# Folding the two masked halves of the softmax scores by a pairwise reduce, and loading lora_B through the sync engine

### Which function is being tuned?

```python
x = x + 0.5 * ffn(layernorm(x))
x = x + attn(layernorm(x))
x = x + 0.5 * ffn(layernorm(x))

def ffn(x):       # W_base 512x512, 8 experts of rank 16, top 2
    w = top-2 of softmax(x @ W_router.T), normalized to a sum of 1
    return x @ W_base.T + b + 2 * einsum(x, lora_A, lora_B, w)

def attn(x):      # 32 query heads, 8 key/value heads, head size 128
    q, k, v = rope(x @ wq), rope(x @ wk), x @ wv
    allowed = (j <= i) & (j > i - 128)
    p = softmax(where(allowed, q @ k.T / sqrt(128), min))
    return (p @ v) @ wo
```

### What does the change do?

The minimum of the two masked blocks was a two-operand instruction over SBUF, written over the first block. It becomes a reduce by minimum over one operand of 128x256 values, seen as 128 pairs whose members lie 128 elements apart, and it writes the last third of `prob`, from which the second exponential now reads. The four loads of lora_B are issued by SyncE, behind x and ahead of mask and rope, and no longer by ScalarE between W_base and the bias.

```diff
@@ sync
+            lbv = rot[:, 0, :].rearrange("p (c e r) -> p c e r", c=OUT // P, e=EXPERTS)
+            for c in range(OUT // P):
+                sp.dma_start(lbv[:, c, :, :], lora_b[:, c * P:(c + 1) * P, :].rearrange("e p r -> p e r")).then_inc(lbr_landed, 16)
             sp.dma_start(mask[:, :], mask_in).then_inc(tables_landed, 16)
             sp.dma_start(rope[:, :, :], rope_in).then_inc(tables_landed, 16)
@@ scalar
-            lbv = rot[:, 0, :].rearrange("p (c e r) -> p c e r", c=OUT // P, e=EXPERTS)
-            for c in range(OUT // P):
-                act.dma_start(lbv[:, c, :, :], lora_b[:, c * P:(c + 1) * P, :].rearrange("e p r -> p e r")).then_inc(lbr_landed, 16)
             act.dma_start(b_stage, b_base.rearrange("(a n) -> a n", a=1)).then_inc(b_landed, 16)
@@ scalar, softmax_exp
-                    last = nc.scalar.activation(prob[:, s % 2, lo:hi], sm[:, s % 2, lo:hi], ACT.Exp,
+                    src = prob[:, s % 2, 2 * P:3 * P] if i else sm[:, s % 2, 0:P]
+                    last = nc.scalar.activation(prob[:, s % 2, lo:hi], src, ACT.Exp,
@@ vector, softmax_min
-                nc.vector.tensor_tensor(sm[:, s % 2, P:2 * P], sm[:, s % 2, P:2 * P], sm[:, s % 2, 2 * P:3 * P],
-                                        ALU.min).then_inc(min_done, 1)
+                nc.vector.tensor_reduce(prob[:, s % 2, 2 * P:3 * P], sm[:, s % 2, P:3 * P].rearrange("p (a n) -> p n a", a=2),
+                                        axis=mybir.AxisListType.X, op=ALU.min).then_inc(min_done, 1)
```

### What did one profiled run look like?

The page is one execution under the profiler, slowest core; times in us unless marked ns, Lnnn a source line. Parts: engine busy times, 40 slices in busy tenths (PEclk is TensorE's granted clock), DMA queues, the critical chain, the costliest instruction groups (busy, mean ns, idle before and its releaser), DMA issues.

```text
span 776.5 us, 13949 instructions
## 1 busy us (share of the span) xinstructions
PE 731.0 (94%) x3692; PEld 606.8 (78%) x3692; DVE 643.7 (83%) x2060; ACT 411.2 (53%) x1122; POOL 392.9 (51%) x466
## 2 busy tenths in 40 slices
PE   5989878999899999999999999998999899988998
PEld 3878667888788877887788788887888788876876
DVE  3888879888888898878888888888878888898795
ACT  1333456655665566556565656565656655554311
POOL 0384537643764375537653665357634764462420
PEclk8899998999999999999999999999999999999999
DMA  9040002200210022001200120002100210020002
GB/s 298 1 177 14 1 0 69 69 1 1 68 56 14 0 68 54 14 0 54 68 14 0 30 80 24 0 5 90 41 0 0 73 49 0 2 109 0 1 29 82
DMA packets 25843, 32.13 MB, mean 41 GB/s; under 512 B 5833, under 2 KB 14281, under 8 KB 25298
## 3 DMA queue, kind: packets, MB, share of 16 engines
q1 hardware_dynamic: 21072, 30.43, 12.3%
q10 hardware_dynamic: 4738, 1.31, 0.8%
HBM read 27.54 MB, written 4.19 MB: 41 GB/s over the span
## 4 chain that ended last, share of the span: by engine, by line
PE 47%; DVE 31%; issue 10%; ACT 9%; ACTq 2%; DVEq 1%; POOL 0%
PE bank L1101 16%; PE bank L1159 12%; DVE sm L813 7%; PE bank L1144 5%; PE bank L1067 4%; ACT prob L549 4%; PE bank L1123 3%; DVE sm L806 3%; DVE rot L777 3%; DVE oT_lo L833 2%; DVE rot L786 2%; DVE pT_hi_lo L827 2%; DVE sm L805 2%; PE bank L1131 2%; ACTq L442 2%
## 5 line engine op out<-in xcount | busy, mean ns | idle before, releaser
L549 ACT ACTIVATE prob<-sm,nmax 128x128 f32<-128x128 f32 x256 | 101.1, 396 | 220.2 <-DVE sm L813 217.7
L365 POOL TENSOR_TENSOR swap<-swap,rope 128x512 f32<-128x512 f32 x80 | 104.9, 1311 | 151.2 <-ACT swap L523 151.2
L372 POOL TENSOR_SCALAR_AFFINE_SELECT pT_hi_lo<-pT_hi_lo 128x256 fp32r<-128x256 f32 x128 | 52.8, 413 | 145.8 <-DVE pT_hi_lo L827 145.0
L813 DVE TENSOR_TENSOR sm<-sm 128x128 f32<-128x128 f32 x128 | 112.1, 876 | 0.0
L523 ACT ACTIVATE swap<-bank 64x512 f32<-64x512 f32 x160 | 95.1, 594 | 9.5 <-PE bank L1101 6.7
L382 POOL TENSOR_TENSOR q_lo<-rot,q_hi 128x512 fp32r<-128x512 f32 x64 | 82.6, 1291 | 7.6 <-ACT q_hi L531 7.6
L821 DVE TENSOR_SCALAR prob<-prob,rinv 128x128 f32<-128x128 f32 x256 | 78.9, 350 | 4.5
L1159 PE MATMUL bank<-wo_hi,oT_hi 128*128 128x512 f32 x256 | 75.1, 415 | 5.0 <-DVE x L840 4.6
L1101 PE MATMUL bank<-xnT_hi,wq_hi 128*128 128x512 f32 x256 | 73.0, 398 | 2.9 <-DVE v_lo L797 1.3
L1101 PE MATMUL bank<-xnT_lo,wq_hi 128*128 128x512 f32 x256 | 73.9, 391 | 0.0
L1101 PE MATMUL bank<-xnT_hi,wq_lo 128*128 128x512 f32 x256 | 72.3, 395 | 0.0
(11 more groups left out here) (148 smaller groups left out, 1724.1 us busy)
## 6 DMA issues: line engine op xcount, KB each, us to landing
raw<-in_L_attn_wq SPq DMA_DIRECT2D x32, 256.0 KB, 3.0
raw<-in_L_attn_wo SPq DMA_DIRECT2D x32, 256.0 KB, 2.7
x<-in_L_attn_x SPq DMA_DIRECT2D x4, 512.0 KB, 7.8
raw<-in_L_attn_wk SPq DMA_DIRECT2D x8, 256.0 KB, 2.6
raw<-in_L_attn_wv SPq DMA_DIRECT2D x8, 256.0 KB, 2.6
out<-x SPq DMA_DIRECT2D x8, 256.0 KB, 2.0
raw<-in_L_ffn_W_base ACTq DMA_DIRECT2D x4, 256.0 KB, 5.5
wb_keep_hi<-q_hi SPq DMA_DIRECT2D x1, 1024.0 KB, 5.0
```

What stands on the lines that cost most here:

```text
L365: nc.gpsimd.tensor_tensor(w, w, tab, ALU.mult).then_inc(t2_done, 1)
L549: last = nc.scalar.activation(prob[:, s % 2, lo:hi], sm[:, s % 2, lo:hi], ACT.Exp, bias=nmax[:, s % 2, i:i + 1], scale=-1.0, accum_out=rsu ...
L813: nc.vector.tensor_tensor(sm[:, s % 2, P:2 * P], sm[:, s % 2, P:2 * P], sm[:, s % 2, 2 * P:3 * P], ALU.min).then_inc(min_done, 1)
```

### How long did it take before?

| what | value |
|---|---|
| time, median of 3 (lowest, highest) | 777.33 us (776.9, 781.51) |
| profiled execution: its own time, its span | 778.18 us, 776.5 us |
| TensorE busy in the span | 731.0 us (94%) |
| VectorE busy | 643.7 us (83%) |
| ScalarE busy | 411.2 us (53%) |
| GpSimd busy | 392.9 us (51%) |
| chain of waits that ended last, by engine | PE 47%, DVE 31%, issue 10%, ACT 9%, ACTq 2% |
| of it, the fold of the masked halves (L813) | 7% |
| of it, the lora_B loads on ScalarE's queue (L442) | 2% |

### What was expected?

TensorE was taken to bound the attention loop nearly everywhere, with 29.9 us of waits as the ceiling. From 777.3 us, 16 for the loop and 7 for the start gave 754.3 us, range 743 to 766.

### What happened to the run time?

Run time went down by 4.1%.

| what | before | after |
|---|---|---|
| time, median (lowest, highest) | 777.51 us (776.9, 781.51) | 746.57 us (746.33, 747.5) |
| ratio, 95% interval | | 0.9594 [0.9561, 0.9627] |
| span of the profiled execution | 776.5 us | 744.6 us |

The account below looks back on a forecast made before the run.

Parts of the forecast that it names:

- What the reduce costs: In the attention loop's fold: the reduce over one operand of 256 elements takes 0.41 us, like the 256-element mask addition.
- Why it doesn't wait: In the loop's fold: the reduce is expected not to wait for GpSimd, as one-operand statistics over SBUF keep to 673 ns.
- VectorE's saving: In the attention loop: VectorE sheds about 0.46 us a slot over 128 slots, 59 us.
- How much reaches the end: In the loop: most of VectorE's 59 us becomes slack; of TensorE's 29.9 us of waits, 16 us go.
- The start: At the kernel's start: without lora_B's issues ScalarE is free when the first transposes end, so about 7 us go.
- The way to slower: In the loop: strided reduce takes 1.4 us, waits for GpSimd; VectorE gains 67 us; near 795 us; slower, chance 0.03.

### Why was the prediction right, and where it was mis-sized?

The cause of the gain is the fold of the masked halves. As a two-operand minimum over SBUF it was held by whatever GpSimd had under way and took 876 ns in the mean; as a reduce over one operand it is not held and takes 425 ns. That alone brings 22.9 us (777.61 to 754.70 us). The lora_B loads off ScalarE's queue alone bring 7.8 us (to 769.77 us); both together, 30.9 us. With the two-operand minimum kept and written to the new destination, beside the moved loads, the kernel took 769.75 us, so the other buffer brings nothing.

- **What the reduce costs.** The prediction priced it at 0.41 us after a 256-element mask addition, independent of GpSimd. It took between 419 and 435 ns in all 128 slots. The step held.
- **Why it doesn't wait.** The prediction argued from "one operand", by the statistics instruction, whose mean is 673 ns. In the trace of the kernel before, 8 of its 24 instructions overlapped a GpSimd addition or multiply by over 0.15 us and took 0.66 to 0.68 us all the same. For the reduce the step held: 90 of 128 had a two-operand GpSimd instruction under way and took no longer. As a rule for one operand it is too wide, so its ground was weaker than it looked. VectorE's scaling of the probabilities has one tensor operand too, and after the change two of them that take 0.48 us alone took 2.04 us beside GpSimd's weight splits. The two timelines of the kernel after, first VectorE, then GpSimd:

```profile
342.57 2.04 DVE L822 TENSOR_SCALAR prob<-prob,rinv 128x128 f32<-128x128 f32 x2
```

```profile
342.00 5.04 POOL L360 TENSOR_TENSOR wo_lo<-raw,wo_hi 128x512 fp32r<-128x512 f32 x4
```

  The reduce and the statistics go through, the two-operand minimum and the scaling do not. The Trainium skill, page "SBUF — State Buffer", section "SBUF: two separate sides", describes a port pair that VectorE and GpSimd take by an exclusive lock for a whole instruction, and counts as its users GpSimd's instructions and those of VectorE that have two SBUF inputs or run in a 2-port performance mode. The traces agree: the held folds end 0.15 us behind GpSimd's instruction, and when GpSimd's multiply and subtraction of 1.28 us were replaced by one-operand selects of 0.62 us, the two-operand fold beside them took 0.50 us (that kernel took 745.91 us with the old fold, GpSimd's busy time having fallen by 106 us). Which mode the scaling ran in no run here shows.
- **VectorE's saving.** Forecast 59 us over the 128 slots. The fold fell by 57.7 us (112.1 to 54.4), VectorE's busy time by 42.7 us (643.7 to 601.0); the rotary sum and the scaling grew by 11.7 us. 39 scalings were held by GpSimd after the change and 17 before.
- **How much reaches the end.** This is the term that was mis-sized: 16 us forecast, 22.9 us measured with the fold alone. The prediction took TensorE's busy time as fixed work and its 29.9 us of idle time as a ceiling, of which a little over half would go; for that share it gave no reason. But a matmul of 512 columns is shown as 0.39 us while the next can start 0.23 us after it, so up to 0.16 us of waiting between two starts appears as busy. Five groups of the loop, with 1,982 matmuls and a granted clock of 1.00 in both kernels, took 401.9 us before and 387.9 us after: 7.3 us less idle and 6.7 us less busy. A group became 2.8 us shorter, 1.5 of it idle time and 1.3 busy. Taken times 8 groups, an estimate, that is 11.7 us of idle time, less than the forecast 16, and 10.7 us of waiting that had been shown as busy. With the fold alone TensorE's busy time over the whole kernel fell by 11.1 us (731.0 to 719.9) with no matmul less. Idle time was no ceiling, and that two misses of the term partly cancelled was luck.
- **The start.** Moving lora_B's loads from ScalarE's queue to SyncE's was forecast at 7 us; it measured 7.8 us alone. ScalarE had issued lora_B for 11.94 us ahead of its first compute; on SyncE the issues took 8.42 us, and no engine waited for them or for a load behind them. TensorE's first product came 7.61 us sooner (19.63 to 12.02 us) and the transposes of the first LoRA product 8.04 us (31.22 to 23.18 us). The 0.4 us between the two may be the clock, which was not tested: its granted level was 0.50 (1.2 GHz) from 16 to 24 us, where TensorE idled until 19.63 us, and 1.00 (2.4 GHz) in the same stretch afterwards.
- **The way to slower.** The prediction's rival was a strided reduce that runs at 1.4 us, far below the mask addition's rate, and still waits for GpSimd, with the kernel near 795 us. Neither was seen: the reduce never took over 0.44 us.

The prediction's sum, 754.3 us, is 7.7 us above the measured 746.57 us: 6.9 from the loop's term and 0.8 from the start's.

What the fold's length is worth, all with the earlier start:

| fold in a slot | time |
|---|---|
| none (the first 128 keys left out for the second 128 tokens) | 741.81 us |
| one reduce, 0.42 us | 746.57 us |
| two-operand minimum, 0.29 or some 1.2 us, mean 0.876 us | 769.77 us |
| two reduces, 0.77 us | 773.77 us |

The first 0.42 us cost 4.8 us of time, and 26.4 us of VectorE's busy time (574.6 to 601.0), since without a fold the scaling was held more. From one reduce to two, 0.35 us more in every slot, cost 27.2 us of time and 39.6 us of busy time (601.0 to 640.6); part of it may be the clock, which was granted at 0.98 in four of six stretches of 80 us of the loop with two reduces, and at 1.00 with one. VectorE is nearly hidden up to the length of one reduce, and beyond it TensorE waits.

### What carries over to other kernels?

Where VectorE and GpSimd both work on SBUF, look at the least and the greatest duration of each VectorE line, not at the mean: two clusters, the upper ending with GpSimd's instruction, are a wait, and an instruction that reads twice as many elements through one operand can be the shorter one. One operand alone is no guarantee, as the scaling shows, so measure the candidate beside a busy GpSimd. What it is worth is told by TensorE's matmuls per stretch rather than by its idle time, as short gaps between matmuls show as busy. Loads of many short rows cost the engine that issues them (lora_B's are 64 bytes long, and its four loads account for nearly all of the 4,738 packets of ScalarE's queue before, of which 578 were left after); give them to one that has nothing to compute. That the short rows are the reason is likely, not tested apart.

### What did the runs show of the hardware that was not expected?

- A one-operand select of GpSimd (0.62 us for 128x512) holds VectorE's two-operand minimum as a two-operand subtraction does (1.28 us): the fold took 0.50 and 1.2 us beside them, 0.29 us alone.
- Taking work from VectorE moves its other instructions into GpSimd's way. With the fold left out, the scaling's mean rose from 367 to 436 ns, and of 54.4 us taken away VectorE's busy time fell by 26.4.
- A reduce over one operand is not held by GpSimd (0.42 to 0.44 us in all 128 slots), while a scaling with one tensor operand is: two took 2.04 us beside weight splits and 0.48 us alone, and the held ones end 0.08 us behind GpSimd's instruction.
- Issuing lora_B's four loads of 64 KB took 11.94 us on ScalarE's queue and 8.42 us on SyncE's; W_base's four of 256 KB took 1.89 us.
